# Gate products with stationary coefficients, and a new order of work in the attention stage of a transformer block

## The diff under test

The gate and coefficient weights (ten columns) are copied into a zeroed tile of 32 columns, `gcw`. For groups 0 to 11 this tile is the stationary operand and the normalised rows are the moving one: the four tiles of a group go to four column groups of 32 and leave the result transposed in 128 partitions. ScalarE copies it (`glT`), TensorE turns it with one transpose in the first tile of the next group, and ScalarE, not VectorE, copies the logits. Four more things move. ScalarE computes `xnT` in place of VectorE. The values' product goes from the end of the second tile to the middle of the third. The context's transpose comes ahead of that of the maxima. VectorE's second layer norm is spread: statistics in the fourth tile, the rows in the first and second tile of the next group, and GpSimd's part follows them.

```diff
     LW = GT * (E + 2)
     lps = g0[:, 0:LW]
+    NC = NG - 4
+    glT = sb("glT", [P, P])
+    gcw = sb("gcw", [P, VB])
     late_lps = {NG - 3: cd[:, 0:LW], NG - 2: bank[5][:, 0:LW], NG - 1: cd[:, 0:LW]}
...
         @block.gpsimd
         def _(pool):
+            pool.memset(gcw[:], 0.0).then_inc(p_gc, 1)
+            pool.wait_ge(p_gc, 1)
+            pool.tensor_copy(gcw[:, 0:E + 2], gc[:]).then_inc(p_gc, 1)
             pool.wait_ge(d_c, 1)
             cvec_bc = cvec[:].unsqueeze(1).broadcast_to([P, GT, D])
+            def inverse(m):
+                wait(pool, d_stb, m + 1)
+                wait(pool, d_xh2, m)
+                pool.tensor_tensor(veb[:], mvb[:, :, 1], eps[:], ALU.add).then_inc(p_b, 1)
+                wait(pool, p_b, m + 1)
+                pool.tensor_tensor(rsb[:], veb[:], nhalf[:], ALU.pow).then_inc(p_rsb, 1)
+            def keep_rows(m, buf):
+                wait(pool, d_xh2, m + 1)
+                pool.tensor_copy(xh2[:, bass.ds(m * GT, GT), 0:D], xh2s[:, buf]).then_inc(p_xh2, 1)
             def step(g, par):
...
                     wait(pool, s_x2[par], nth(g, par), 16 * NG)
                     pool.tensor_tensor(x2[:, par], xin[:, par], xag[:, par], ALU.add).then_inc(p_x2, 1)
+                if valid(g - 2, NG - 2):
+                    inverse(g - 2)
                 if valid(g + 2):
...
                     wait(pool, p_c, n + 5, 5 * NG)
                     pool.tensor_tensor(r2[:, par], pw[:, 3], nhalf[:], ALU.pow).then_inc(p_r, 1)
-                if valid(g - 1):
-                    wait(pool, d_stb, g)
-                    wait(pool, d_xh2, g - 1)
-                    pool.tensor_tensor(veb[:], mvb[:, :, 1], eps[:], ALU.add).then_inc(p_b, 1)
-                    wait(pool, p_b, g)
-                    pool.tensor_tensor(rsb[:], veb[:], nhalf[:], ALU.pow).then_inc(p_rsb, 1)
                 if valid(g + 2):
                     wait(pool, d_x1, g + 3)
...
                     pool.tensor_tensor(x3[:, bass.ds((g + 2) * GT, GT), :], x1[:, par], cvec_bc,
                                        ALU.add).then_inc(p_x3, 1)
-                if valid(g - 1):
-                    wait(pool, d_xh2, g)
-                    pool.tensor_copy(xh2[:, bass.ds((g - 1) * GT, GT), 0:D], xh2s[:, o]).then_inc(p_xh2, 1)
+                if valid(g - 2, NG - 2):
+                    keep_rows(g - 2, par)
+                if isinstance(g, int) and g - 1 in (NG - 2, NG - 1):
+                    inverse(g - 1)
+                    keep_rows(g - 1, o)
             groups(pool, step, FIRST, LAST, LO, HI)
...
                         nc.scalar.activation(pt[:, q].rearrange("p r b c -> p (r b c)"),
                                              pair[:].rearrange("p r c -> p (r c)"), ACT.Exp).then_inc(e_exp, 1)
+                    if t == 0 and valid(g - 4, NC):
+                        wait(act, t_lt, g - 3)
+                        nc.scalar.copy(logits[:, bass.ds((g - 4) * GT, GT), :],
+                                       g0[:, P:2 * P].rearrange("p (t w) -> p t w", t=GT)[:, :, 0:E + 2]
+                                       ).then_inc(e_lg, 1)
+                    if t == 0 and valid(g + 1):
+                        wait(act, t_b, g + 2)
+                        wait(act, t_v, g)
+                        nc.scalar.activation(xnT[:, o], g1[:], ACT.Identity, bias=cols[:, C_B1:C_B1 + 1],
+                                             scale=cols[:, C_G1:C_G1 + 1]).then_inc(e_xn, 1)
                     if t == 1 and valid(g + 1):
                         queries(o, 3, 4).then_inc(e_qm, 1)
...
                         nc.scalar.copy(pvs[:, t % 2].rearrange("p c q -> p (c q)"), sums).then_inc(e_pv, 1)
                     turned(g, T, t, par)
+                    if t == 3 and valid(g - 3, NC):
+                        wait(act, t_l, g - 2)
+                        wait(act, t_lt, g - 3)
+                        nc.scalar.copy(glT[:], g0[:, 0:P]).then_inc(e_gl, 1)
                     if t == 2 and valid(g + 1):
                         values(g, o)
...
                                       src.rearrange("p (t e) -> p t e", t=GT)).then_inc(d_lg, 1)
+            def second_moments(m):
+                wait(dve, d_x3, m + 1)
+                settle(nc.vector, idle[:, 0:1])
+                for i in range(GT):
+                    last = nc.vector.bn_stats(st6b[:, i], x3[:, m * GT + i, :])
+                last.then_inc(d_bsb, 1)
+                wait(dve, d_bsb, m + 1)
+                settle(nc.vector, idle[:, 0:1])
+                for i in range(GT):
+                    last = nc.vector.bn_aggr(mvb[:, i], st6b[:, i])
+                last.then_inc(d_stb, 1)
+            def second_rows(m, buf, lo, hi):
+                wait(dve, p_rsb, m + 1)
+                wait(dve, t_b2, m - 1)
+                wait(dve, p_xh2, m - 1)
+                for i in range(lo, hi):
+                    last = nc.vector.tensor_scalar(xh2s[:, buf, i], x3[:, m * GT + i, :],
+                                                   mvb[:, i, 0:1], rsb[:, i:i + 1], ALU.subtract, ALU.mult)
+                return last
             def normalise(T, t):
...
                     normalise(T - 1, t + 1)
                     maxima(T, t)
-                    if t == 0 and valid(g - 4, NG - 3):
+                    if t == 0 and isinstance(g, int) and g == NG:
                         keep_logits(g - 4)
-                    if t == 0:
-                        if valid(g + 1):
-                            wait(dve, t_b, g + 2)
-                            wait(dve, t_v, g)
-                            nc.vector.tensor_scalar(xnT[:, o], g1[:], cols[:, C_G1:C_G1 + 1],
-                                                    cols[:, C_B1:C_B1 + 1], ALU.mult, ALU.add).then_inc(d_xnT, 1)
                     if t == 1 and valid(g + 2):
                         wait(dve, p_c, (g + 2) * 5 + 2, 5 * NG)
...
                                                            rs[:, par, i:i + 1], ALU.subtract, ALU.mult)
                         last.then_inc(d_x1, 1)
+                    if t == 1 and valid(g - 2, NG - 2):
+                        second_rows(g - 2, par, 2, GT).then_inc(d_xh2, 1)
                     if t == 0 and valid(g + 2):
                         wait(dve, p_x2, g + 3)
...
                                                     K["bout"][:].unsqueeze(1).broadcast_to([P, 4, D]),
                                                     ALU.add).then_inc(d_xa, 1)
+                    if t == 0 and valid(g - 2, NG - 2):
+                        second_rows(g - 2, par, 0, 2)
                     if t == 2 and valid(g - 1):
                         wait(dve, t_o, g)
...
                         nc.vector.tensor_tensor(xg, xg, g1[:].rearrange("p (t d) -> p t d", t=GT),
                                                 ALU.add).then_inc(d_x3, 1)
-                        wait(dve, d_x3, g)
-                        settle(nc.vector, idle[:, 0:1])
-                        for i in range(GT):
-                            last = nc.vector.bn_stats(st6b[:, i], x3[:, (g - 1) * GT + i, :])
-                        last.then_inc(d_bsb, 1)
-                        wait(dve, d_bsb, g)
-                        settle(nc.vector, idle[:, 0:1])
-                        for i in range(GT):
-                            last = nc.vector.bn_aggr(mvb[:, i], st6b[:, i])
-                        last.then_inc(d_stb, 1)
+                    if t == (2 if isinstance(g, int) and g >= NG - 1 else 3) and valid(g - 1):
+                        second_moments(g - 1)
                     if t == 3 and isinstance(g, int) and g == NG:
                         keep_logits(g - 3)
-                    if t == 3 and valid(g - 1):
-                        wait(dve, p_rsb, g)
-                        wait(dve, t_b2, g - 2)
-                        wait(dve, p_xh2, g - 2)
-                        for i in range(GT):
-                            last = nc.vector.tensor_scalar(xh2s[:, o, i], x3[:, (g - 1) * GT + i, :],
-                                                           mvb[:, i, 0:1], rsb[:, i:i + 1], ALU.subtract, ALU.mult)
-                        last.then_inc(d_xh2, 1)
+                    if t == 3 and isinstance(g, int) and g - 1 in (NG - 2, NG - 1):
+                        second_rows(g - 1, o, 0, GT).then_inc(d_xh2, 1)
                     if t == 3 and isinstance(g, int) and g - 2 in (NG - 2, NG - 1):
                         keep_logits(g - 2)
...
                 last.then_inc(t_l, 1)
+            def route_wide(m, buf):
+                wait(pe, e_x2n, m + 1)
+                for i in range(GT):
+                    last = nc.tensor.matmul(g0[i * VB:(i + 1) * VB, 0:P], gcw[:],
+                                            x2nT[:, buf, i * P:(i + 1) * P], start=True, stop=True)
+                last.then_inc(t_l, 1)
             def turn(T, t):
...
                     wait(pe, e_mt, T + 2, NT)
                     wait(pe, e_ct, T - 1, NT)
```

(52 more changed lines are left out.)

## The computation

```python
x = x + xattn(layernorm(x), ctx, ctx)      # autocorrelation attention, x is (128, 64, 128)
# then the block (sequences of 64 tokens, 16 heads of 8):
xn = LN(x, ln1); q, k, v = split(xn @ Wqkv + bqkv)
attn = softmax(q @ k.T / sqrt(8))
x = x + (attn @ v) @ Wo + bo
xn2 = LN(x, ln2)
probs = softmax(xn2 @ gate_w)              # 8 experts, the best one is taken
moe = ffn[argmax(probs)](xn2) * max(probs)
rm = gelu(xn2 @ rW1 + rb1) @ rW2 + rb2     # shared expert
coef = softmax(xn2 @ coef_w + coef_b)      # 2 coefficients
out = x + moe * coef[0] + rm * coef[1]
```

## Baseline

| | before |
|---|---|
| median of three runs | 665.54 us |
| profiled execution | 665.33 us, span 663.4 us |
| TensorE busy (matmul / weight load) | 582.2 us (88%) / 461.7 us (70%) |
| VectorE, ScalarE, GpSimd busy | 437.8, 362.0, 333.9 us |
| mean granted TensorE clock | 0.977 |
| attention | about 66 to 400 us of the span |
| one group in its steady part | 20.21 us (L659 starts at 240.27 and at 260.48) |

### One profiled run, no edit

One profiled execution on the slowest core, in us unless ns is written; L12 is line 12 of the kernel. 1 busy time (PEld: TensorE's weight loads), 2 busy tenths in 40 slices (PEclk: granted clock), 3 DMA queues, 4 the chain that ended last, 5 costly groups with the idle time before them and its releaser, 6 DMA issues. The chain is left out here.

```text
span 663.4 us, 20006 instructions
## 1 busy us (share of the span) xinstructions
PE 582.2 (88%) x6820; PEld 461.7 (70%) x6822; DVE 437.8 (66%) x1422; ACT 362.0 (55%) x827; POOL 333.9 (50%) x371
## 2 busy tenths in 40 slices
PE   3773789889899889899889978999999999999994
PEld 2553655556565566565566656689998999999993
DVE  5874455867667776667776545765564777777772
ACT  1550276666766656766666743543443456655662
POOL 7440651434334434344433011277775488888885
PEclk9996899999999999999999998999999999999997
DMA  7760552022022221122211033976653355555543
GB/s 197 223 182 6 142 142 66 18 81 60 24 82 80 79 79 43 37 80 79 79 40 40 1 97 99 349 217 181 178 163 108 81 71 66 75 68 68 72 59 29
DMA packets 95649, 63.69 MB, mean 96 GB/s; under 512 B 7267, under 2 KB 86836, under 8 KB 95348
## 3 DMA queue, kind: packets, MB, share of 16 engines
q1 hardware_dynamic: 80756, 49.17, 26.9%
q0 software_dynamic: 12464, 9.19, 9.9%
q10 hardware_dynamic: 2384, 4.74, 1.9%
HBM read 36.23 MB, written 26.85 MB: 95 GB/s over the span
## 5 line engine op out<-in xcount | busy, mean ns | idle before, releaser
L1184 POOL DMA_INDIRECT out<-ysb,number x71 | 113.4, 1597 | 34.1 <-issue 21.3
L1218 ACT ACTIVATE hT<-pair,w1b 128x128 f32<-128x128 f32 x284 | 81.2, 368 | 61.1 <-PE pair L1473 61.1
L723 ACT ACTIVATE pt<-pair 128x1024 f32<-128x1024 f32 x64 | 65.7, 1026 | 61.4 <-PE pair L923 61.3
L775 DVE TENSOR_REDUCE nmx<-spair 128x16 bf16<-128x1024 f32 x64 | 78.2, 1221 | 10.4 <-PE spair L895 8.3
L1178 POOL DMA_INDIRECT xs_dram<-xh,slot x64 | 64.3, 1004 | 37.5 <-issue 19.2
L659 POOL TENSOR_TENSOR veb<-mvb,eps 128x4 f32<-128x4 f32 x16 | 3.2, 200 | 144.6 <-DVE mvb L850 144.6
L1459 PE MATMUL bank<-w,hT 128*128 x568 | 75.3, 276 | 0.6 <-DVE yb L1364 0.4
L1473 PE MATMUL pair<-xsT,w1b 128*128 128x128 f32 x568 | 75.0, 275 | 0.0
L911 PE MATMUL pair<-qm,km 64*128 64x256 f32 x512 | 72.6, 402 | 0.0
L1459 PEld LDWEIGHTS bank<-w,hT 128*128 128x128 f32 x568 | 69.1, 192 | 1.2 <-issue 1.2
L1473 PEld LDWEIGHTS pair<-xsT,w1b 128*128 128x128 f32 x568 | 69.1, 192 | 0.0
(11 more groups left out here) (217 smaller groups left out, 1190.2 us busy)
## 6 DMA issues: line engine op xcount, KB each, us to landing
xin<-in_x SPq DMA_DIRECT2D x32, 256.0 KB, 3.6
xs_dram<-blank SPq DMA_DIRECT2D x18, 260.0 KB, 3.9
xsl<-xs_dram SPq DMA_DIRECT2D x36, 130.0 KB, 2.3
cin<-in_ctx SPq DMA_DIRECT2D x16, 256.0 KB, 3.4
x_dram<-x SPq DMA_DIRECT2D x16, 256.0 KB, 2.3
xt_dram<-x2nT SPq DMA_DIRECT2D x16, 256.0 KB, 2.1
xg<-xt_dram SPq DMA_DIRECT2D x16, 256.0 KB, 3.3
x2g<-x_dram SPq DMA_DIRECT2D x16, 256.0 KB, 3.7
```

Of the source, the lines that this page charges most:

```text
L723: nc.scalar.activation(pt[:, q].rearrange("p r b c -> p (r b c)"), pair[:].rearrange("p r c -> p (r c)"), ACT.Exp).then_inc(e_exp, 1)
L775: nc.vector.tensor_reduce(nmx[:, t % 2, :, 0:8], spair[:].rearrange("p r (n k) -> p r n k", k=L), AX.X, ALU.max, negate=True).then_inc(d_m ...
L1184: pool.indirect_dma_start(out, bass.IndirectOffsetOnAxis(ap=number[:, v % YB:v % YB + 1], axis=0), ysb[:, v % YB], None, compute_op=ALU.ad ...
L1218: last = nc.scalar.activation(hT[:, k, j], pair[:, k, j * P:(j + 1) * P], ACT.Gelu, bias=w1b[:, 2 * par + k, FF + j:FF + j + 1])
```

## On the chip

The changed kernel took 638.45 us in the median (637.04 to 640.14, four runs), against 667.63 us for the kernel before over its four runs (665.24 to 670.87). The profiled execution took 640.14 us, its span 638.3 us where it was 663.4.

A forecast was written before the change was run, and what follows sets the result against it. TensorE's busy time and few waits, in program order, set the attention stage's pace. Terms 0.64 + 0.5 + 0.6 + 0.3 - 0.5 give about 1.5 us per group, 18 us over twelve groups: likeliest 648 us, range 641 to 657.

The forecast's parts named there:

- The number of groups: Attention stage, sixteen groups: twelve have the gain of about 1.5 us whole, some of the others half, 18 us in all.
- The gates, 0.64 us of a group: Gate product: 0.97 us of weight loads per group give way to eight 128-column matmuls of about 0.33 us, saving 0.64 us.
- xnT, 0.5 us: Query product's wait for VectorE's xnT, 0.5 us per group: ScalarE makes xnT about 0.5 us sooner, right behind its exponential.
- The values, 0.6 us of cover less 0.5 us of new wait: Values cover the third tile's wait, about 0.6 us; TensorE's earlier arrival at ScalarE's second-tile sums copy loses about 0.5 us.
- The fourth tile, 0.3 us from two changes of order: Context's transpose ahead of the maxima's and second norm's statistics behind them give perhaps 0.3 us more in the fourth tile.
- The way to a slower kernel: Added ScalarE work and VectorE's row normalisation delay exponentials and maxima over 1.5 us per group: about 673 us; slower chance 0.03.

## Afterwards

### Why the prediction was wrong in size

**What made the kernel faster.** Four parts, nearly independent, take 1.8 us off each steady group of the attention stage (20.08 to 18.28), and 26.5 us off the stage (309.7 to 283.2). Undone one at a time in the changed kernel, they cost, per group and over the stage: `xnT` on ScalarE 0.60 and 8.5 us, the spread second norm 0.48 and 7.0, the wide gate product 0.50 and 6.3, the values in the third tile 0.24 and 3.6. The order of the two transposes is worth -0.03 and 1.0. The sums, 1.79 and 26.4 us, make up the whole. No single part is the cause; the largest is `xnT`, which alone in the kernel before took 0.68 us off the group and 9.4 off the stage (659.06 us for the kernel, against 667.47 beside it).

**What bounds the stage.** The prediction had it that TensorE's instructions in program order set the pace. That held: what shortened a piece of that order or a wait in it came out at the end, and its matmul time stayed at 583 us in a span of 638.

**The number of groups.** This step failed, and it cost the most: 4.5 of the 8.6 us that the forecast of 18 us lacked. The prediction said that twelve groups have the gain whole and some others half, but twelve times 1.5 us is already its 18 us: the others were counted at nothing. Only the gate product is limited to twelve groups by the diff. Undone, it cost 6.3 us over the stage, twelve times 0.5; the others cost 8.5, 7.0 and 3.6 us, which is 14 to 15 times their 0.60, 0.48 and 0.24. Counted from scores to scores, the three groups ahead of the first gate product gained 4.1 us (56.1 to 52.0), the twelve with it 22.1 us (241.1 to 219.0, 1.84 each), and the last tiles 0.4 us. So 4.5 us lay outside the twelve groups.

**The gates, 0.64 us of a group.** The reading from the weighted sums, 20 ns for 64 columns and so 0.33 us for eight matmuls of 128, was near: TensorE took 0.36 or 0.46 us until the next scores, in place of 1.00. But the wide product also begins 0.09 us later behind the transpose ahead of it, and its undoing cost 0.50 us. The added transpose was hidden, as forecast. The Trainium skill, "TensorEngine Tiling (Array Packing)", section "Theoretical Speedup", puts the gain of a dimension of at most 32 at up to four times. Here eight 128-column matmuls in four column groups were busy 0.43 us, and the values' eight over the full array 1.16 us, 2.7 times, which lies within that bound.

**xnT, 0.5 us.** Right in kind, a little small: 0.60 undone, 0.68 alone. The 0.5 us was TensorE's idle time ahead of the query product's matmuls. Its weight loads show more: they began 0.89 us behind those of the maxima's transpose before, and 0.19 us behind them with `xnT` alone on ScalarE, 0.70 us sooner. The Trainium skill, "TensorEngine Tiling (Array Packing)", section "PSUM Bottleneck", advises to empty PSUM with both ScalarE and VectorE, as both kernels do. Here one 128x512 copy-out moved between them, with 0.78 us on one and 0.80 us on the other, so the gain came from when each was free.

**The values, 0.6 us of cover less 0.5 us of new wait.** This step failed: its own figures do not give the 0.5. ScalarE's copy of the sums ended 0.60 us before TensorE wanted it; with TensorE a microsecond earlier and ScalarE 0.4, nothing would be lost. That the values' leaving brings ScalarE forward was wrong too: with the values back in the second tile the copy ended 10.21 us into the group, and 10.19 in the changed kernel. TensorE came there 0.95 us earlier, the tile's difference, against 0.65 us of slack, and the new wait is 0.27 us on its matmuls (0.34 on its loads: 0.67 for the 0.33 that always stands there). With `xnT` both engines came another 0.75 us earlier (10.94 before the change), which changed nothing between them. The cover was about 0.5 us, and the net 0.24 us in place of 0.1.

**The fourth tile, 0.3 us from two changes of order.** The split failed, and the term was too small: undone one at a time, the two changes add up to 0.45 us of a group. The spread second norm is worth 0.48 us of the group, 0.41 of it in the fourth tile: with the statistics back ahead of the maxima these start 2.65 us into that tile, with them behind 2.21. The context's transpose ahead of the maxima's, which was to give part of it, gives nothing in a steady group: with the old order the group took 18.25 us. It gives 0.19 us only in a fourth tile that has no gate product.

**The sum.** Forecast about 1.5 us in 12 groups, 18 us. Measured 26.6 us from scores to scores: 4.1 us more than that in the twelve groups, and 4.5 us in the others. Within a group the terms missed by -0.14 (gates), 0.10 (`xnT`), 0.14 (values) and 0.15 us (second norm and order): 0.25 us in all, of which the gates' miss took a part back. The medians, 665.54 us when it was made and 638.45 after, differ by 27.1 us. The way to a slower kernel, that ScalarE and VectorE hold up exponentials and maxima, did not come: the maxima's waits left the list, and the rows of the second norm got faster. Its 673 us had no sum of its own.

### What to carry to other kernels

When an engine runs its program in order and is almost never idle, list its few waits and ask of each not which engine is slow but which instruction stands ahead of the one waited for: here `xnT` behind the maxima and the maxima behind the statistics, on an engine idle a third of the time, were worth more (0.60 and 0.48 us of a group) than the saved weight loads (0.50). Measure how much slack a wait has today before you price the one that a move will make. Count separately for each part of a change in how many turns of the loop it holds. A small product against a wide stationary operand pays mostly weight loads; swapped, with the few columns stationary in column groups, it cost about half (0.50 us of 1.00 went) and its extra transpose was free where TensorE waited anyway.

### What the runs showed of the hardware

VectorE's rows of the second norm took longer where GpSimd worked on wide operands beside them. In the timeline of the changed kernel two rows took 0.57 us in the first tile (from 250.82), with GpSimd on 128x4 operands from 250.98 on, and 1.33 us in the second (from 255.41), beside GpSimd's 128x512 products. The mean went from 0.72 to 0.52 us when the four left the fourth tile, two for the first and two for the second. No run changed GpSimd's work alone, so that it is the cause is not shown.

The rest of the kernel is less steady than the stage. From the last weighted sum to the end of the span, with nearly the same code, the eight traces show 263.7 to 269.5 us, and the stage's first weighted sum comes at 86.2 to 91.4 us. Single-part differences of 3 to 8 us are therefore read from the stage's own time. The kernels' medians rose more than the stage in four of the five undoings, as with `xnT` back on VectorE, 13.1 us against 8.5; they were measured in other series than the changed kernel's 638.45 us. What moves the rest was not tried.

Of two neighbouring groups of the changed kernel one has 0.10 us more before the scores behind its wide product (0.46 against 0.36). It repeats every second group, as the loop's body does; the reason stays open.
